# Idle bf16 products around the second layer's maxima, and a wait for weights moved from GpSimd to VectorE

## The chip, the cores and the metric

The kernel runs on one core of one Trainium2 chip. The metric is the device time of one execution in microseconds; lower is better. The engines are TensorE (PE), VectorE (DVE), ScalarE (ACT), GpSimd (POOL) and SyncE (SP, which here only issues DMAs and waits); each runs its own instruction stream in order, and they meet at semaphores.

## What is computed

64 images of 3x96x96 are cut into 36 patches of 16x16 and embedded into 128 channels with a layer norm; 128 text rows are appended, so a sequence has 164 rows of 128. Then two attention layers and a mixture of experts follow:

```
h = concat([tok(x), txt], axis=1)                      # (64, 164, 128)
h = h + attn0(layernorm(h))                            # 8 heads of 16, rotary, biased
x1 = layernorm(layernorm(h)); x = layernorm(h) + attn1(x1)   # 8 heads of 16
x2 = layernorm(x)
gate_v, gate_i = top_k(softmax(x2 @ wr), 2)            # 64 experts, at most 656 rows each
moe = sum over the 2 choices of gate * (gelu(x2 @ w1[e] + b1[e]) @ w2[e] + b2[e])
out = h + x + moe                                      # float32
```

Softmax rows are computed as exp(score - max): the maxima come from a bf16 copy of the scores, the exponentials from float32 scores.

## The kernel before

**Attention.** Images go two at a time, p = 0 and 1, each in four PSUM banks of its own. Work is written in halves: `half(light, heavy)` sets the light work of one image and layer (projection, bf16 `max_scores`, their maxima on DVE, `max_turn` that turns them over for a sum into `qm`) beside the heavy work of the other image (float32 `scores`, exponentials on ACT, `weighted`, normalisation). A tuple such as light = (lp, la, lnum) is image slot, layer (0 the first, 1 the second) and pair number. Four halves make a pair of images, and 32 pairs follow each other in a loop whose order is the same on all engines (`schedule`). PE's order inside a half is written out by hand in its `half`. In a half whose light work is of the second layer (la == 1) PE does `scores`, `out_project`, `scores`, `turn`, `project` (lines 572 and 575), then `max_scores` (line 602) for the two parts of the rows s = 0 and 1, each in two parts i; between s = 0 and s = 1 stands `weighted` (line 621) of the heavy image; `max_turn` (line 611) comes last. `max_scores` for s = 1 waits until DVE has reduced the same banks for s = 0. The next half begins with `scores` (line 562), which wait for `qm`, an addition on DVE (line 1325). ACT copies `qkb` and `qk` out of PSUM behind `project` (lines 836 to 841).

**Experts.** The chosen rows are scattered to per-expert slots in DRAM. Then 228 blocks of 128 rows are worked off in order of the experts, four in a ring (RING), 57 times through a loop. A block is `turn_slots` (line 740), `first_product` (line 747), GELU on ACT (line 893), `second_product` (line 754). DVE does `copy_slots` for the block two ahead (weights out of the ring `wring`, line 1397; turned rows `eT`, line 1400; row numbers, line 1402) and then `results` (line 1407). POOL does `write_rows`: row indices `eu` (line 1050) and an indirect DMA that scatters the results (line 1054). SP loads the weights of one expert after another into a ring of four and counts `weights_ready`. Which expert a block needs stands in small tables (`wait_u`, `now_u`, `soon_u`); each engine that needs one reads four entries into registers once per iteration. Before the change POOL reads `wait_u` (line 1059, with a range check of each entry), waits for `weights_ready` and passes that on to DVE by the semaphore `block_open`:

```python
            def open_block(loaded):
                pool.wait_ge(weights_ready, loaded)
                pool.sem_inc(block_open, 1)
```

POOL opens block 4m+p+3 at the head of `write_rows(m, p)`; DVE waits for it in `copy_slots`.

Of the kernel before, what the change touches and what calls it, by code (L numbers as in the profile page):

```python
# [19 lines left out]
BF16 = mybir.dt.bfloat16  # L20
ALU = mybir.AluOpType
# [35 lines left out]
def program(nc, x, txt, w_tok, b_tok, ln_g, ln_b, moves, ident_d, tri, rope, w_qk0, b_qk0, w_v0, b_v0,  # L57
            w_o0, w_qk1, one_row, w_v1, w_o1, g1, be1, g2, be2, w_r, w1, b1, w2, b2, out):
    with ExitStack() as ctx:
# [3 lines left out]
        def sem(name):  # L63
            return ctx.enter_context(nc.semaphore(name))
# [213 lines left out]

        weights_in = sems("weights_in")
        weights_ready = sem("weights_ready")  # L280
        block_open = sem("block_open")
        rows_in = [sem(f"rows_in{p}") for p in range(RING)]
        number_done = sem("number_done")
        number_used = sem("number_used")
# [203 lines left out]
        def _(pe):  # L488
# [126 lines left out]
            def weighted(p, a, n):  # L615
# [6 lines left out]
                                            pT[p][:, s, 2 * j + g, :], start=(s == 0), stop=(s == 1))  # L622
                ins.then_inc(o_ps[p], 1)

            def out_project(p, a, n):
                pe.wait_ge(oT_ready[p], c2(n, a))
                for t in range(2):
                    for g in range(2):
                        ins = pe.matmul(bank(p, 2, HALF, t * H, (t + 1) * H), oT[p][:, g, t * HALF:(t + 1) * HALF],  # L629
                                        (wo0 if a == 0 else wo1)[:, g, :], start=(g == 0), stop=(g == 1))  # L630
                ins.then_inc(y_ps[p], 1)
# [22 lines left out]
            def half(light, heavy, more=True):  # L654
                lp, la, lnum = light
                if heavy:
                    hp, ha, hn = heavy
                    scores(hp, ha, hn, 0, 0)
                if la == 1:
                    out_project(lp, 0, lnum)  # L660
                    if heavy:
                        scores(hp, ha, hn, 0, 1)
                        scores(hp, ha, hn, 1, 0)
                    if not first(lnum):
                        counts(lp, lnum - 1)
                    if heavy:
                        scores(hp, ha, hn, 1, 1)
                    pe.wait_ge(xh_ready[lp], c2(lnum, 1))
                    turn(lp, 0, xh[lp], xT_ps[lp])
                    project(lp, 1, lnum)  # L670
                    for s in range(2):
                        for i in range(2):
                            max_scores(lp, 1, lnum, s, i)
                        if heavy and s == 0:
                            weighted(hp, ha, hn)
                        if heavy and ha == 0 and not first(hn) and s == 0:
                            turn_rows(hp, hn - 1)
                else:
                    if more:
                        pe.wait_ge(xh_ready[lp], c2(lnum, 0))  # L680
                        if not first(lnum):
                            pe.wait_ge(oT_ready[lp], c2(lnum - 1, 1))
                        turn(lp, 0, xh[lp], xT_ps[lp])
                    if not first(lnum):
                        out_project(lp, 1, lnum - 1)
                    if more:
                        project(lp, 0, lnum)
                        project_partners(lp, lnum)
                    if heavy:
                        scores(hp, ha, hn, 0, 1)  # L690
                        scores(hp, ha, hn, 1, 0)
                    if more:
                        for i in range(2):
                            max_scores(lp, 0, lnum, 0, i)
                    if heavy:
                        scores(hp, ha, hn, 1, 1)
                    if more:
                        for i in range(2):
                            max_scores(lp, 0, lnum, 1, i)
                    if heavy:  # L700
                        weighted(hp, ha, hn)
                        if ha == 0 and not first(hn):
                            turn_rows(hp, hn - 1)
                if heavy and ha == 0 and not first(hn) and la == 1:
                    logits(hp, hn - 1)
                if more:
                    max_turn(lp, la, lnum)
                if heavy and ha == 0 and not first(hn) and la == 0:
                    logits(hp, hn - 1)

# [204 lines left out]
        def _(pool):  # L915
# [121 lines left out]

            pool.wait_ge(choices_zeroed, 16 * (B // 2))
            settled(pool)
            def open_block(loaded):  # L1040
                pool.wait_ge(weights_ready, loaded)
                pool.sem_inc(block_open, 1)  # L1042

            def write_rows(m, p, loaded):
                if loaded is not None:
                    open_block(loaded)
                pool.wait_ge(number_done, m * RING + (p + 1))
                pool.wait_ge(ey_out[p], m * 16 + 16)
                settled(pool)
                pool.tensor_scalar(eu[p][:, :], number[p][:, :], BIG, None, ALU.add).then_inc(number_used, 1)  # L1050
                pool.wait_ge(number_used, m * RING + (p + RING + 1))
                pool.wait_ge(ey_ready, m * RING + (p + 3))
                settled(pool)
                pool.indirect_dma_start(choice_y[:, :], bass.IndirectOffsetOnAxis(ap=eu[p][:, 0:1], axis=0),  # L1054
                                        ey[p][:, :], None, bounds_check=CHOICES - 1, oob_is_err=False
                                        ).then_inc(ey_out[p], 16)

            def needed(n):
                return nc.values_load_multi_w_load_instructions(wait_u[:, bass.ds(n, RING)], [pool.engine],  # L1059
                                                                min_val=1, max_val=E)[1]  # L1060

            last = BLOCKS_MAX // RING - 1
            pool.sem_inc(number_used, RING)
            pool.wait_ge(table_step, 13)
            for loaded in needed(0)[1:]:
                open_block(loaded)
            with pool.Fori(0, last) as it:
                for p, loaded in enumerate(needed(it * RING + RING)):
                    write_rows(it, p, loaded)
            for p in range(RING):  # L1070
                write_rows(last, p, needed(BLOCKS_MAX)[0] if p == 0 else None)

        @block.vector
        def _(dve):
# [276 lines left out]
            def block_tables():  # L1351
# [26 lines left out]
                at = lambda table, o: table[:, o:o + BLOCKS_MAX]  # L1378
                dve.tensor_tensor(chunk, count64[0:1, :], begun, ALU.subtract).then_inc(table_step, 1)
                dve.tensor_scalar(at(expert_u, 3), past, float(E - 1), None, ALU.min)  # L1380
                dve.tensor_scalar(at(wait_u, 1), past, 1.0, float(E), ALU.add, ALU.min)
                dve.tensor_copy(at(now_u, 4), turn_of)
                dve.tensor_copy(at(soon_u, 2), turn_of).then_inc(table_step, 1)
                dve.wait_ge(table_step, 10)
# [6 lines left out]
            block_tables()  # L1391

            def copy_slots(m, p, look):
                dve.wait_ge(block_open, m * RING + (p + 1))
                if not (first(m) and p < 2):
                    dve.wait_ge(h_ps, m * 16 + (4 * p - 4))
                dve.tensor_copy(w1c[p % 2].rearrange("p (f q) -> p f q", f=FC),  # L1397
# [6 lines left out]
            def results(m, p, look):  # L1404
# [2 lines left out]
                dve.tensor_tensor(ey[p][:, :], ps[:, 6 + p % 2, 0:128],  # L1407
                                  b2r[:, bass.ds(look[1], 1), :].rearrange("p o h -> p (o h)"), ALU.add).then_inc(ey_ready, 1)

            block_order(dve, lambda m: list(zip(entries(dve, soon_u, m * RING + RING, RING - 1), entries(dve, now_u, m * RING + RING, RING - 1))),  # L1410
                        copy_slots, lambda m, p, look: None, results)


# [108 lines left out]
```

## Time and profile before

| what | us |
|---|---|
| median of 3 runs | 2899.93 (2898.8 to 2903.09) |
| the profiled execution's own time | 2903.23 |
| its span on the core | 2901.6 |
| PE, DVE, POOL, ACT busy | 2194.4, 1831.2, 1514.7, 1065.5 |
| mean granted TensorE clock | 0.877 of full speed |

Durations come from the one profiled execution; its time is 1.6 us over its span and 3.3 us over the median. Busy times overlap and say nothing of what is on the path. The granted clock of a stretch is a mean of two levels, 1.2 GHz (0.5) and 2.4 GHz (1.0). POOLq and the like stand for an engine's own sequencer (register reads, waits, issuing).

### The profile page before, as it was taken

The page shows a single profiled execution, that of the slowest core. Times are in us where ns is not written, and L with a number is a line of the kernel's source. Part 1 is how long each engine was busy: PE and PEld are TensorE (multiplying, and loading weights), DVE is VectorE, ACT ScalarE, POOL GpSimd, SP SyncE. Part 2 cuts the span into 40 slices and gives each one's busy share as a digit, 9 for nine tenths or more (in the row PEclk, how much of TensorE's full clock was granted, in tenths as well). Part 3 has the DMA queues.
Part 4 walks back from the last instruction along what each step waited for, and adds up shares of the span by engine and source line. Part 5 has one row for each costly group of instructions (what it writes and reads, how often), then busy time and mean ns, then how long its engine had stood idle before and what let it go on. Part 6 is the DMA issues. An engine that isn't in the chain of part 4 may idle for free.

```text
span 2901.6 us, 65107 instructions
## 1 busy us (share of the span) xinstructions
PE 2194.4 (76%) x19022; PEld 1926.0 (66%) x19023; DVE 1831.2 (63%) x5459; ACT 1065.5 (37%) x2544; POOL 1514.7 (52%) x1835
## 2 busy tenths in 40 slices
PE   4548788888888887888888888878866777777750
PEld 3437677767777776777676777767755777777750
DVE  3346777777777777777777777777753444444438
ACT  0013433444344434344433434343333444444430
POOL 0224655655555555555656555555554555555540
PEclk9768888988889888888888889888878999999985
DMA  6960000000000000000000000000013443411117
GB/s 170 202 139 11 17 15 12 12 12 12 17 10 11 11 13 12 12 9 9 10 10 13 8 9 9 9 11 11 8 40 117 150 147 114 123 52 25 26 41 197
DMA packets 182119, 133.00 MB, mean 46 GB/s; under 512 B 43037, under 2 KB 161386, under 8 KB 182089
## 3 DMA queue, kind: packets, MB, share of 16 engines
q10 hardware_dynamic: 89760, 62.00, 9.0%
q1 hardware_dynamic: 55752, 58.56, 6.7%
q0 software_dynamic: 36576, 12.07, 2.2%
q8 instruction: 15, 0.25, 0.0%
q14 instruction: 16, 0.12, 0.0%
HBM read 78.98 MB, written 68.51 MB: 51 GB/s over the span
## 4 chain that ended last, share of the span: by engine, by line
PE 41%; issue 19%; DVE 19%; ACT 7%; POOL 5%; SPq 3%; POOLq 3%; DMA 2%; DVEq 1%; ACTq 0%
PE ps L562 15%; PE ps L621 6%; PE ps L572 6%; PE ps L629 5%; DVE rt L1272 4%; DVE mx L1184 3%; PE ps L602 3%; POOL eu L1050 2%; PE ps L575 2%; PE ps L611 2%; DVE qkb L1280 2%; DVE qm L1325 2%; ACT big L795 2%; ACT qkb L836 2%; POOLq L1059 2%
## 5 line engine op out<-in xcount | busy, mean ns | idle before, releaser
L562 PE MATMUL ps<-qm,keys 128*82 128x164 f32 x4096 | 742.9, 336 | 66.9 <-DVE qm L1325 66.9
L562 PEld LDWEIGHTS ps<-qm,keys 128*82 128x82 f32 x4096 | 633.8, 170 | 98.7 <-issue 58.4
L795 ACT ACTIVATE big<-ps 82x656 f32<-82x656 f32 x512 | 363.3, 709 | 791.9 <-PE ps L562 791.9
L1184 DVE TENSOR_REDUCE mx<-ps 82x4 f32<-82x656 f32 x512 | 411.8, 835 | 126.3 <-PE ps L602 118.0
L998 POOL DMA_INDIRECT slots_x<-x,scu x256 | 366.7, 1433 | 110.8 <-issue 110.8
L893 ACT ACTIVATE big<-ps,b1c 128x128 f32<-128x128 f32 x912 | 260.6, 368 | 356.9 <-PE ps L747 356.7
L1054 POOL DMA_INDIRECT choice_y<-big,eu x228 | 263.1, 1154 | 223.5 <-DVE big L1407 131.5
L747 PE MATMUL ps<-big,keys 128*128 128x128 f32 x1824 | 260.7, 287 | 143.5 <-DVE big L1400 143.1
L747 PEld LDWEIGHTS ps<-big,keys 128*128 128x128 f32 x1824 | 223.4, 193 | 170.2 <-issue 126.2
L1397 DVE COPY keys<-spare 128x512 f32 x228 | 142.6, 625 | 305.2 <-POOLq L1042 260.2
L1017 POOL TENSOR_TENSOR qk<-rt 128x656 f32<-128x656 f32 x64 | 143.8, 2247 | 344.6 <-DVE rt L1272 344.6
L817 ACT ACTIVATE keys<-qk 32x328 f32<-32x328 f32 x512 | 241.8, 472 | 14.1 <-POOL qk L1017 8.1
L754 PE MATMUL ps<-spare,big 128*128 x1824 | 243.0, 277 | 0.1
L754 PEld LDWEIGHTS ps<-spare,big 128*128 128x128 f32 x1824 | 223.1, 193 | 1.2 <-issue 1.0
L602 PE MATMUL ps<-qkb 16*82 16x164 bf16 x2048 | 139.8, 247 | 104.4 <-ACT qkb L836 51.6
L572 PE MATMUL ps<-xhT,wqk 128*128 128x164 f32 x1024 | 175.7, 315 | 38.2 <-ACT xhT L803 37.0
L629 PE MATMUL ps<-wo,oT 128*82 128x128 f32 x1024 | 192.7, 351 | 2.0 <-DVE oT L1288 2.0
L602 PEld LDWEIGHTS ps<-qkb 16*82 16x82 bf16 x2048 | 68.6, 111 | 185.7 <-ACT qkb L836 66.1
L621 PE MATMUL ps<-big,va 82*32 82x164 f32 x4096 | 169.6, 306 | 24.7 <-ACT big L795 24.6
L572 PEld LDWEIGHTS ps<-xhT,wqk 128*128 128x128 f32 x1024 | 150.2, 196 | 51.2 <-ACT xhT L803 47.4
L629 PEld LDWEIGHTS ps<-wo,oT 128*82 128x82 f32 x1024 | 174.8, 215 | 7.3 <-DVE oT L1288 2.4
L960 POOL TENSOR_SCALAR ve<-mv 82x2 f32<-82x2 f32 x64 | 11.9, 185 | 272.9 <-DVE mv L1159 272.9
(174 smaller groups left out, 3491.4 us busy)
## 6 DMA issues: line engine op xcount, KB each, us to landing
spare<-in_w SPq DMA_DIRECT2D x128, 256.0 KB
slots_x<-zeros ACTq DMA_DIRECT2D x4, 5289.0 KB, 48.2
big<-slots_x ACTq DMA_DIRECT2D x228, 64.5 KB
choice_y<-zeros ACTq DMA_DIRECT2D x32, 328.0 KB
store<-in_x SPq DMA_DIRECT2D x64, 108.0 KB
big<-choice_y ACTq DMA_DIRECT2D x16, 320.0 KB
spare<-choice_y ACTq DMA_DIRECT2D x16, 320.0 KB
slots_x<-x,scu POOLq DMA_INDIRECT x256, 4.0
```

The lines of the kernel that those rows point to most:

```text
L562: ins = pe.matmul(bank(p, j, HALF, g * N, (g + 1) * N), keys[p][:, j, g, s * HALF:(s + 1) * HALF], qm[p][:, g, :], start=True, stop=True)
L572: pe.matmul(bank(p, g // 2, 128, (g % 2) * N, (g % 2 + 1) * N), (wqk0 if a == 0 else wqk1)[:, g, :], xhT[p][:, :], start=True, stop=True)
L602: ins = pe.matmul(bank(p, j, HALF, g * N, (g + 1) * N), qkb[p][r:r + HD, g, s * HALF:(s + 1) * HALF], qkb[p][r:r + HD, 2 + g, :], start=Tr ...
L621: ins = pe.matmul(ps[32 * j:32 * j + 32, 4 * p, g * N:(g + 1) * N], va[p][:, s, 4 * g + j, :], pT[p][:, s, 2 * j + g, :], start=(s == 0), ...
L629: ins = pe.matmul(bank(p, 2, HALF, t * H, (t + 1) * H), oT[p][:, g, t * HALF:(t + 1) * HALF], (wo0 if a == 0 else wo1)[:, g, :], start=(g ...
L747: pe.matmul(ps[:, 2 + f, 0:128], w1c[p % 2][:, f * 128:(f + 1) * 128], eT[p % 2][:, :], start=True, stop=True).then_inc(h_ps, 1)
L754: ins = pe.matmul(ps[:, 6 + p % 2, 0:128], hT[p % 2][:, f, :], wring[:, bass.ds(b, 1), F + f * H:F + (f + 1) * H].rearrange("p o h -> p (o ...
L795: act.activation(pT[p][:, s, 4 * half:4 * half + 4, :].rearrange("p (b g) n -> p b (g n)", b=2), R[p][0:HALF, 2 * half:2 * half + 2, 0:2 * ...
L893: act.activation(hT[p % 2][:, f, :], ps[:, 2 + f, 0:128], ACT.Gelu_apprx_tanh, bias=b1c[:, bass.ds(look[0], 1), f]).then_inc(gelu_done, 1)
L998: pool.indirect_dma_start(slots_x[0:SLOTS, :], bass.IndirectOffsetOnAxis(ap=scu[p][:, t, k:k + 1], axis=0), x2[p][:, t, k, :], None, bound ...
L1054: pool.indirect_dma_start(choice_y[:, :], bass.IndirectOffsetOnAxis(ap=eu[p][:, 0:1], axis=0), ey[p][:, :], None, bounds_check=CHOICES - 1 ...
L1184: dve.tensor_reduce(mx[p][:, s, :].rearrange("p (g j r) -> p j g r", g=2, j=4)[:, b:b + 2, :, HD], R[p][0:HALF, b:b + 2, 0:2 * N].rearrang ...
```

## The change

Two edits. First, `idle_products(p, count)` issues products of the identity with zeros, 128 columns by 512, in bf16, into bank 3 of an image's PSUM, whose content nobody reads before it is written anew. In a half with light work of the second layer: two behind `project`, and, with a heavy image, two behind `weighted`, one behind the first and two behind the second `max_scores` of s = 1, two behind `max_turn`. In a half with light work of the first layer: one behind `weighted` and one behind `max_turn`. Second, `block_open` goes: DVE itself reads `wait_u` (shifted by one place) and waits for `weights_ready` in `copy_slots`; POOL's loop has `write_rows` alone.

```diff
+            def idle_products(p, count):
+
+                for _ in range(count):
+                    pe.matmul(bank(p, 3, 128, 0, 512), ident[:, :].bitcast(BF16)[:, 0:128],
+                              zeros[:, :].bitcast(BF16)[:, 0:512], start=True, stop=True)
...
                     project(lp, 1, lnum)
+                    idle_products(lp, 2)
                     for s in range(2):
                         for i in range(2):
                             max_scores(lp, 1, lnum, s, i)
+                            if heavy and s == 1:
+                                idle_products(hp, 1 + 1 * i)
                         if heavy and s == 0:
                             weighted(hp, ha, hn)
+                            idle_products(hp, 2)
...
                     if heavy:
                         weighted(hp, ha, hn)
+                        idle_products(hp, 1)
...
                     max_turn(lp, la, lnum)
+                    if heavy:
+                        idle_products(hp, 2 if la == 1 else 1)
...
-            def open_block(loaded):
-                pool.wait_ge(weights_ready, loaded)
-                pool.sem_inc(block_open, 1)
-
-            def write_rows(m, p, loaded):
-                if loaded is not None:
-                    open_block(loaded)
+            def write_rows(m, p):
...
-            pool.wait_ge(table_step, 13)
-            for loaded in needed(0)[1:]:
-                open_block(loaded)
-            with pool.Fori(0, last) as it:
-                for p, loaded in enumerate(needed(it * RING + RING)):
-                    write_rows(it, p, loaded)
-            for p in range(RING):
-                write_rows(last, p, needed(BLOCKS_MAX)[0] if p == 0 else None)
+            with pool.Fori(0, BLOCKS_MAX // RING) as it:
+                for p in range(RING):
+                    write_rows(it, p)
...
-                dve.tensor_scalar(at(wait_u, 1), past, 1.0, float(E), ALU.add, ALU.min)
+                dve.tensor_scalar(at(wait_u, 2), past, 1.0, float(E), ALU.add, ALU.min)
...
             def copy_slots(m, p, look):
-                dve.wait_ge(block_open, m * RING + (p + 1))
+                dve.wait_ge(weights_ready, look[2])
...
+            def needed(m):
+                return nc.values_load_multi_w_load_instructions(
+                    wait_u[:, bass.ds(m * RING + RING, RING)], [dve.engine], min_val=1, max_val=E)[1]
+
+            block_order(dve, lambda m: list(zip(entries(dve, soon_u, m * RING + RING, RING - 1),
+                                                entries(dve, now_u, m * RING + RING, RING - 1), needed(m))),
                         copy_slots, lambda m, p, look: None, results)
```

## Rows read from the trace of the kernel before

**Rows 1.** The page's chain that ended last, shares of the span by engine.

```profile
PE 41%; issue 19%; DVE 19%; ACT 7%; POOL 5%; SPq 3%; POOLq 3%; DMA 2%; DVEq 1%; ACTq 0%
```

**Rows 2.** Stretches: from:to, length, busy by engine, PEclk, DMA share, GB/s.

```profile
290.00:2150.00 1860.00, 1541.37 (x13970) 1334.06 (x13968) 1352.52 (x3869) 750.33 (x1513) 1076.99 (x1272) 0.87 0.05 11
2190.00:2806.00 616.00, 473.58 (x3852) 444.93 (x3852) 254.79 (x905) 260.44 (x909) 334.57 (x448) 1.00 0.31 90
```

**Rows 3.** Stretches of eight halves from `max_turn` to `max_turn`; their sum.

```profile
1126.65:1142.37 15.72, 12.17 (x124) 10.11 (x123) 11.25 (x40) 7.95 (x18) 10.69 (x13) 0.95 0.04 8
...
1174.01:1186.99 12.98, 11.79 (x121) 10.09 (x118) 10.10 (x20) 5.13 (x11) 7.78 (x11) 1.00 0.00 0
...
1202.71:1220.22 17.51, 13.10 (x111) 11.49 (x112) 12.27 (x46) 7.39 (x16) 8.44 (x11) 0.79 0.06 12
1220.22:1235.16 14.94, 13.78 (x115) 12.14 (x115) 11.23 (x25) 4.30 (x8) 8.66 (x10) 0.80 0.08 19
...
sum 122.88, PE 101.94 PEld 88.19 DVE 89.51 ACT 49.56 POOL 71.13; mean PE 12.74 PEld 11.02 DVE 11.19 ACT 6.20 POOL 8.89
```

**Rows 4.** Timeline of PE, 1140 to 1180 us: start, length, instructions, [idle before <-releaser].

```profile
1143.86 2.45 PE L562 MATMUL ps<-qm,keys 128*82 128x164 f32 x8 [0.68 <-DVE qm L1325]
...
1174.01 0.51 PE L611 MATMUL ps<-ident,mx 82*128 82x82 f32 x4
1175.23 1.31 PE L562 MATMUL ps<-qm,keys 128*82 128x164 f32 x8 [0.71 <-DVE qm L1325]
```

**Rows 5.** Timeline of PE in a half with second-layer light work.

```profile
1192.53 0.19 PE L648 MATMUL ps<-ohs,trib 82*82 82x64 bf16 x1
...
1192.67 0.20 PE L652 MATMUL ps<-ohs,allb 82*82 82x64 bf16 x1
...
1197.85 0.34 PE L602 MATMUL ps<-qkb 16*82 16x164 bf16 x4 [0.81 <-ACT qkb L836]
...
1202.71 0.54 PE L611 MATMUL ps<-ident,mx 82*128 82x82 f32 x2 [1.05 <-DVE mx L1184]
```

**Rows 6.** Chain in the expert stage, 2619 to 2642 us: start, length, what.

```profile
2624.82 0.32 POOLq L1059
...
2625.86 0.15 POOLq L1059
...
2626.52 0.53 POOL eu L1050
...
2634.06 0.25 POOL eu L1050
...
2636.99 0.54 POOL eu L1050
```

**Rows 7.** Timeline of all engines in the expert stage.

```profile
2629.28 1.06 PE L747 MATMUL ps<-big,keys 128*128 128x128 f32 x8
2629.68 0.29 DVE L1407 TENSOR_TENSOR big<-ps,big 128x128 f32<-128x128 f32 x1 [0.73 <-PE ps L754]
...
2630.23 0.63 DVE L1397 COPY keys<-spare 128x512 f32 x1 [0.27 <-PE ps L747]
...
2630.29 1.51 POOL L1054 DMA_INDIRECT choice_y<-big,eu  x1 [0.96 <-DVE big L1407]
...
2630.78 0.28 DVE L1400 COPY big<-ps 128x128 f32<-128x128 f32 x1
...
2631.20 1.16 PE L747 MATMUL ps<-big,keys 128*128 128x128 f32 x8
2631.50 0.29 DVE L1407 TENSOR_TENSOR big<-ps,big 128x128 f32<-128x128 f32 x1 [0.38 <-PE ps L754]
...
2632.97 1.05 POOL L1054 DMA_INDIRECT choice_y<-big,eu  x1 [0.90 <-POOL eu L1050]
...
2633.06 0.62 DVE L1397 COPY keys<-spare 128x512 f32 x1 [1.26 <-POOLq L1042]
```

**Rows 8.** Timeline of DVE in the half of rows 5: the last two maxima.

```profile
1201.07 1.58 DVE L1184 TENSOR_REDUCE mx<-ps 82x4 f32<-82x656 f32 x2 [0.98 <-PE ps L602]
```

More of the change, by code:

```diff
@@ L280, in program @@
         weights_ready = sem("weights_ready")
-        block_open = sem("block_open")
         rows_in = [sem(f"rows_in{p}") for p in range(RING)]
@@ L1056, in write_rows @@
                                         ).then_inc(ey_out[p], 16)
[L1058 to L1062, printed above, removed]
             pool.sem_inc(number_used, RING)
-            pool.wait_ge(table_step, 13)
-            for loaded in needed(0)[1:]:
-                open_block(loaded)
-            with pool.Fori(0, last) as it:
-                for p, loaded in enumerate(needed(it * RING + RING)):
-                    write_rows(it, p, loaded)
-            for p in range(RING):
-                write_rows(last, p, needed(BLOCKS_MAX)[0] if p == 0 else None)
+            with pool.Fori(0, BLOCKS_MAX // RING) as it:
+                for p in range(RING):
+                    write_rows(it, p)
         @block.vector
@@ L1408, in results @@
                                   b2r[:, bass.ds(look[1], 1), :].rearrange("p o h -> p (o h)"), ALU.add).then_inc(ey_ready, 1)
-            block_order(dve, lambda m: list(zip(entries(dve, soon_u, m * RING + RING, RING - 1), entries(dve, now_u, m * RING + RING, RING - 1))),
+            def needed(m):
[3 more added lines that the diff above has]
+                                                entries(dve, now_u, m * RING + RING, RING - 1), needed(m))),
                         copy_slots, lambda m, p, look: None, results)
```

## The prediction

> **What bounds the kernel now.** I read the views in this order: the page's chain of waits, the stretches by stage, the stretches of single halves with the granted clock, the timelines of the halves, then the timeline and chain of the expert stage. Over the whole run TensorE (PE) carries 41% of the chain, "issue" 19%, VectorE (DVE) 19%, GpSimd (POOL) 5% and its sequencer POOLq 3% [rows 1]. Two stages hold 2476 of 2901.6 us: attention, 1860 us at a mean granted clock of 0.87, and the experts, 616 us at 1.00 [rows 2]. The idle products belong to the first, the moved wait to the second.
>
> In attention the halves repeat in a pattern of eight, two pairs of images in 122.88 us, four halves of each layer. Same work, different clock: a first-layer half takes 12.98 us when the clock is 1.00 throughout and as long as 14.94 at 0.80. A second-layer half takes 15.72 us at 0.95 and as long as 17.51 at 0.79 [rows 3]. The clock has two levels, 1.2 and 2.4 GHz, and a mean is a mix of them. Eight score instructions take 2.45 us at the low level and 1.31 at the high one, in the same place behind the same wait for DVE [rows 4]; so the low level costs the chain, it is not hidden. The excess over halves of 12.98 and 15.72 is 122.88 - 4 x (12.98 + 15.72) = 8.08 us in two pairs, 4.04 us in one, and over 32 pairs 129 us. That is all the clock can give back.
>
> What does PE do before the clock falls? In the second-layer half the maxima are thin work: four short K=16 products after 0.81 us of idle and, later, 1.05 us of idle before `max_turn` [rows 5]. The longest halves are that of the second layer and the one behind it [rows 3].
>
> In the expert stage four blocks take 10.47 us (from one late `eu` to the next) [rows 6], 57 times, 597 us; the other 19 us of the 616 are start and waits for weights. The cycle runs through POOL. DVE's copy of the weights sits idle 1.26 us before it starts, with POOL's `block_open` as releaser [rows 7]. POOL opens a block only after it has issued the scatter of the block four before, so DVE and PE go at POOL's pace. And once in four blocks POOL reads its table: from 2624.82 to 2626.01, with `eu` starting only at 2626.52 [rows 6].
>
> **The change, part by part.** A pair gets 22 idle products: nine in each second-layer half, two in each first-layer half; some 700 in all. One streams 512 bf16 columns. The five bf16 products of `counts`, 64 columns each, start 35 ns apart (0.14 us from first to last) [rows 5]; eight times that is 0.28 us, an upper bound since part of the 35 ns is fixed. At 2.4 GHz a column per tick would be 0.21 us (an estimate), the lower. I take 0.24.
>
> Seven of the nine are covered in the second layer. Two behind `project` (0.48 us) lie in the 0.81 us wait for ACT's `qkb`. One between the last two maxima lies beside a DVE reduction of some 0.8 us (1.58 for two [rows 8]). Two after them lie in the 1.05 us before `max_turn`, and two after `max_turn` in the 0.68 to 0.71 us before `scores`, which wait for DVE's `qm` [rows 4, 5]. If the cover were gone each costs its 0.24, and at the low level double, which still nearly fits. The two behind `weighted` are not covered: DVE already waits 0.98 us for the score products queued behind them [rows 8], so the last maxima, `max_turn`, `qm` and the next `scores` all come 0.48 us later. In a first-layer half the one behind `weighted` delays `max_turn`, which starts with no idle before it [rows 4], by 0.24; the one after it lies in the 0.71 us wait. On the path per pair: 2 x 0.48 + 2 x 0.24 = 1.44 us, 46 us in 32 pairs. Nothing of DVE, ACT or a DMA is moved; the products write a bank that is free at that point and queue on PE alone.
>
> What the clock gives back lies between nothing and 129 us. I take all of it: the added products stand in just the stretches that precede the low level, nine times 0.24 = 2.2 us of full-width work in a half where PE idles 0.81 + 1.05 us around the maxima. Net: 129 - 46 = 83 us.
>
> The Trainium skill (TensorE: Matmul & The Clock Gate, section "HAM oscillation — how this bites in real kernels") lays the fall of the clock to long waits that leave PE idle between bursts of products. By that rule idles of at most 1.05 us would not bring it down, idle products would have nothing to prevent, and this part would be a loss of its price. The rows disagree: the clock falls here with no longer idle than that. I go by the rows.
>
> In the expert stage POOL loses the table read, the wait for weights and the increment; its scatters and `eu` stay. DVE loses the wait for `block_open` and gains the wait for weights at the same place, and a third table read in each four blocks, with four range checks that its other two reads do not have. Cost of that read: POOL's same read takes 1.19 us, some 1.3 with the step to the next instruction [rows 6]. DVE's two reads with the loop's end cost 1.56 - 0.55 = 1.01 us: `results` to weight copy takes 0.55 us inside the loop body (2629.68 to 2630.23) and 1.56 across its end (2631.50 to 2633.06) [rows 7]. Behind the reads in DVE's queue stand the weight copy, the copy of `eT` and `results`; PE waits for `eT`. Count from a start of `results`: copy at 1.56 + 1.3 = 2.86, `eT` 0.55 later at 3.41, its end (0.28) at 3.69, PE's first product 0.14 later at 3.83; without reads PE starts at 1.52 (2629.68 to 2631.20). Bubble 2.31 us. PE's own pace is 1.92 us a block (2629.28 to 2631.20) [rows 7], so four blocks take 4 x 1.92 + 2.31 = 9.99 us.
>
> POOL alone would need 1.09 + 0.25 + 0.90 = 2.24 us a block (scatter to `eu`, `eu`, idle up to the next scatter) [rows 6, 7], 8.96 for four; it no longer sets the pace. Bounds for four blocks are thus 8.96, if DVE's reads are hidden, and 10.47. I take 9.99, built from the nearest rows: 0.48 x 57 = 27 us, less 2 for weight waits that grow when blocks come sooner: 25 us.
>
> The sum against this execution's own 2903.2 us (span 2901.6): 2903 - 83 - 25 = 2795. The median of the runs is 3.3 us lower, so 2792; I say 2793.
>
> **Rivals.** (a) The clock falls on half as often: the gain is 64 us, and products at the low level cost double there, price about 60; with the experts' 25 the time is 2875. For it: a product behind `weighted` is too late for a fall decided during the maxima. Against: the stretch that falls holds several products.
>
> (b) The clock does not answer to the idle products at all. They multiply zeros, and only a run shows whether such work counts. Place: the four positions behind `weighted` in a pair. Price 46 us, about 57 with a quarter of the time at the low level; 2903 + 57 - 25 = 2935. It decides once less than about 33 us of the 129 comes back. The Trainium skill's rule above ends on the same side. Against: the low level follows thin work, and this work is full width.
>
> (c) In the experts DVE's reads are hidden because POOL no longer ties it and it may run ahead: 8.96 us for four, (10.47 - 8.96) x 57 = 86, some 80 after weights; 2740. Against: `eT` for a block is needed one block later, so PE has no store of work over 2.3 us.
>
> (d) POOL stays the bound. A scatter that starts 0.06 us after DVE's weight copy takes 1.51 us, one that starts 0.09 before it 1.05 [rows 7]: 0.46 more. Four such in an iteration give 8.96 + 1.84 = 10.8 us, slower than now by 0.3 x 57 = 19; with the clock's gain 2840, and 2820 at no change. The Trainium skill (SBUF — State Buffer, section "Who interferes with whom") says that such a DVE copy and GpSimd exclude each other and the first to start keeps the port; the trace agrees with 1.51 against 1.05. Against: one scatter in four collides now.
>
> **How the numbers follow.** Forecast (2775 to 2820) 0.55, (a) 0.15, (b) 0.10, (c) 0.11, (d) 0.09. The range 2735 to 2875 holds the forecast, (c), (d) and half of (a), and leaves (b) and the worse half of (a) out. Only (b), and the worst of (a), end slower: 0.11. Within 0.2% (6 us, about what a measurement here tells from no change) 0.03. Faster 0.86.
>
> **What would show it.** Right: the attention stage's mean clock rises from 0.87 towards 1.00, the pattern of eight shrinks from 122.88 to near 117.5 us with no half over 16.5 us; expert iterations near 10.0 us, POOL idle before its scatters, DVE's weight copy waiting only for weights. Wrong: clock still near 0.87 with halves longer by 0.24 to 0.5 us (b); low stretches left behind second-layer halves (a); iterations at 9 us (c) or still above 10.4 with scatters of 1.5 us (d). If the price of an idle product is over 0.28 us, the gaps do not cover the seven, and the net is smaller than I say.

## The result, and the profile after

| | before | after |
|---|---|---|
| median of 14 runs each, us | 2898.7 (2896.03 to 2904.65) | 2863.57 (2850.81 to 2893.48) |
| ratio, 95% interval | | 0.9881 (0.9861 to 0.99) |
| profiled execution, its span | 2903.23, 2901.6 | 2873.76, 2871.9 |
| mean granted clock | 0.877 | 0.923 |
| attention, first `max_turn` to last | 1953.4 | 1935.8 |
| experts, first weight copy to last | 620.7 | 612.8 |

The change made the kernel 35 us faster: the side and the range of the forecast hold, but 108 us were forecast. Of the 29.7 us that the span lost, attention gave 17.7 and the experts 7.9; the rest is an earlier start (3.2), the stretch between the two stages (2.7) and a tail longer by 1.9. The runs after also lie 43 us apart, those before 9.

The chain of the page after, to be read against [rows 1]: PE and "issue" gave up share, POOL and DVE's sequencer (DVEq) took it.

```profile
PE 38%; DVE 21%; issue 15%; POOL 9%; DVEq 6%; ACT 5%; SPq 3%; DMA 2%; ACTq 1%; POOLq 0%
```

The two stages after (columns as in [rows 2]): the clock in attention rose from 0.87 to 0.95, not to 1.00, and in the experts it went from 1.00 to 0.98.

```profile
290.00:2122.00 1832.00, 1629.67 (x14531) 1273.61 (x14530) 1342.72 (x3838) 740.99 (x1500) 1069.18 (x1261) 0.95 0.05 11
2163.00:2776.00 613.00, 467.74 (x3836) 447.42 (x3836) 257.39 (x906) 261.20 (x905) 316.81 (x447) 0.98 0.31 91
```

Eight halves after, cut at `max_turn` as in [rows 3]. A pair is four of them: first layer beside second, two of the second layer, and a fourth with first-layer light work again.

```profile
549.67:564.18 14.51, 13.78 (x119) 11.70 (x118) 10.10 (x20) 4.67 (x9) 6.57 (x9) 0.86 0.00 0
564.18:581.45 17.27, 15.33 (x133) 11.31 (x131) 11.51 (x40) 7.99 (x18) 11.91 (x14) 0.89 0.05 10
581.45:597.91 16.46, 14.28 (x122) 10.82 (x121) 11.83 (x46) 7.08 (x15) 7.21 (x11) 0.91 0.06 15
597.91:612.01 14.10, 12.51 (x117) 10.17 (x118) 11.14 (x26) 4.51 (x9) 8.74 (x11) 1.00 0.10 24
612.01:625.08 13.07, 12.13 (x119) 10.15 (x118) 10.30 (x20) 5.10 (x10) 7.72 (x10) 1.00 0.00 0
625.08:641.19 16.11, 13.89 (x132) 10.65 (x130) 11.06 (x40) 7.78 (x18) 10.74 (x14) 1.00 0.04 9
641.19:657.11 15.92, 13.25 (x120) 9.68 (x120) 12.09 (x46) 7.29 (x16) 8.24 (x11) 1.00 0.07 16
657.11:672.60 15.49, 13.77 (x117) 10.76 (x118) 11.33 (x26) 4.94 (x9) 10.03 (x12) 0.91 0.10 22
sum 122.93, PE 108.94 PEld 85.25 DVE 89.36 ACT 49.36 POOL 71.18; mean PE 13.62 PEld 10.66 DVE 11.17 ACT 6.17 POOL 8.90
```

Two things are seen here. Low stretches are left: this pattern sums to 122.93 us, no less than the 122.88 before; over the whole stage (31.75 pairs from the first to the last `max_turn`) a pair takes 60.97 us against 61.53 before. And the four halves at 1.00 throughout sum to 13.07 + 16.11 + 15.92 + 14.10 = 59.20 us: the fourth, with the same light work as the first, takes 1.03 us longer though the clock is full.

Where the clock fell in the half from 564.18 us (timeline of PE after): the two idle products behind `project` still last 0.60 us together; the next pair lasts 0.92 and the last 1.04, so the fall lies at the second pair. Before it PE did thin work: the K=16 products of the maxima after short waits for ACT, and `weighted` with 32 columns of weights.

```profile
574.08 0.60 PE L627 MATMUL ps<-zeros,ident 128*128 128x512 bf16 x2
...
575.05 0.34 PE L601 MATMUL ps<-qkb 16*82 16x164 bf16 x4 [0.37 <-ACT qkb L848]
...
576.07 0.34 PE L601 MATMUL ps<-qkb 16*82 16x164 bf16 x4 [0.68 <-ACT va L853]
576.33 1.32 PE L620 MATMUL ps<-big,va 82*32 82x164 f32 x32
577.59 0.92 PE L627 MATMUL ps<-zeros,ident 128*128 128x512 bf16 x2
...
580.09 1.04 PE L627 MATMUL ps<-zeros,ident 128*128 128x512 bf16 x2
```

Between the first and the last `max_turn` the granted clock falls 29 times after the change, 80 times before. Of the 29 falls 21 lie in second-layer halves. The other eight lie in the fourth half, about where `weighted` starts, behind the K=16 maxima of the first layer and a short wait; the nearest idle products ahead are some 12 us earlier, behind `max_turn`. Before the change no fall lay in that half. Its `weighted` takes 1.32 us at the full clock (610.53 us) and, where the clock fell,

```profile
669.86 2.42 PE L620 MATMUL ps<-big,va 82*32 82x164 f32 x32 [0.38 <-ACT big L807]
```

What the fourth half waits for at full clock, by the timeline of DVE: `rs` of the next image, which POOL works out (1.77 us after the change), and `xm`, for which the light image's products wait, stands behind that in DVE's queue. In the kernel before, at the low clock (0.80 [rows 3]), the same place in DVE's timeline shows PE late by another 0.49 us when DVE comes to `xm`, so PE set the time there:

```profile
1226.18 0.42 DVE L1176 TENSOR_TENSOR xm<-ps,xin 82x256 f32<-82x256 f32 x1 [0.49 <-PE ps L629]
```

And after the change, with `xm` behind the wait and no wait for PE:

```profile
1399.10 0.60 DVE L1161 TENSOR_SCALAR xh<-hin,mv,rs 82x128 f32<-82x128 f32 x2 [1.77 <-POOL rs L965]
1399.62 0.41 DVE L1172 TENSOR_TENSOR xm<-ps,xin 82x256 f32<-82x256 f32 x1
```

The experts after, all engines, around the head of an iteration, to be read against [rows 7]. Four blocks take 2735.01 - 2724.88 = 10.13 us, and POOL's scatters last 1.05 in the mean, none near the 1.51 of [rows 7].

```profile
2721.81 0.29 DVE L1403 TENSOR_TENSOR big<-ps,big 128x128 f32<-128x128 f32 x1 [0.67 <-PE ps L766]
...
2724.88 0.61 DVE L1393 COPY keys<-spare 128x512 f32 x1 [2.78 <-issue]
...
2725.82 1.16 PE L759 MATMUL ps<-big,keys 128*128 128x128 f32 x8 [2.24 <-DVE big L1396]
...
2726.83 1.06 POOL L1060 DMA_INDIRECT choice_y<-big,eu  x1 [1.25 <-DVE big L1403]
...
2735.01 0.61 DVE L1393 COPY keys<-spare 128x512 f32 x1 [2.78 <-issue]
```

The chain of waits through that head shows what the 2.78 us are: the new read of four table entries (0.34), and behind it four range checks, one every 0.28 us. For 1.5 us DVE's sequencer works on nothing but line 1407.

```profile
2723.16 0.34 DVEq L1407
...
2723.53 0.19 DVEq L1407
...
2723.81 0.19 DVEq L1407
...
2724.09 0.18 DVEq L1407
...
2724.37 0.18 DVEq L1407
```

### The profile page after: what moved, and what is told of

The parts are those of the page before. It is cut to its first block, busy times and chain, and to the rows that moved or that the text cites. A ratio compares the mean times of both kernels' runs of the same rounds, so it can differ in the third digit from the quotient of the medians.

```text
span 2871.9 us, 66295 instructions
## 1 busy us (share of the span) xinstructions
PE 2287.6 (80%) x19725; PEld 1869.2 (65%) x19726; DVE 1832.1 (64%) x5459; ACT 1064.3 (37%) x2544; POOL 1496.6 (52%) x1834
## 4 chain that ended last, share of the span: by engine, by line
PE 38%; DVE 21%; issue 15%; POOL 9%; DVEq 6%; ACT 5%; SPq 3%; DMA 2%; ACTq 1%; POOLq 0%
PE ps L561 7%; PE ps L759 5%; PE ps L620 5%; PE ps L766 4%; DVE rt L1268 4%; PE ps L571 4%; POOL slots_x L1010 3%; PE ps L627 3%; PE ps L601 3%; DVEq L1407 2%; POOL rs L965 2%; DVE qkb L1276 2%; DVE stat L1150 2%; ACT big L807 2%; PE ps L634 2%
## 5 line engine op out<-in xcount | busy, mean ns | idle before, releaser
L561 PE MATMUL ps<-qm,keys 128*82 128x164 f32 x4096 | 672.8, 315 | 25.9 <-DVE qm L1321 24.4
L561 PEld LDWEIGHTS ps<-qm,keys 128*82 128x82 f32 x4096 | 579.8, 158 | 85.8 <-issue 57.5
L1060 POOL DMA_INDIRECT choice_y<-big,eu x228 | 239.8, 1052 | 288.7 <-DVE big L1403 133.6
L627 PE MATMUL ps<-zeros,ident 128*128 128x512 bf16 x703 | 260.6, 434 | 0.0
L601 PE MATMUL ps<-qkb 16*82 16x164 bf16 x2048 | 167.3, 255 | 88.6 <-ACT va L853 43.5
L601 PEld LDWEIGHTS ps<-qkb 16*82 16x82 bf16 x2048 | 80.2, 115 | 214.0 <-ACT qkb L848 55.6
L620 PE MATMUL ps<-big,va 82*32 82x164 f32 x4096 | 178.4, 317 | 24.7 <-ACT big L807 24.6
L620 PEld LDWEIGHTS ps<-big,va 82*32 82x32 f32 x4096 | 123.9, 113 | 54.2 <-ACT big L807 36.6
```

What stands on the lines that cost most here:

```text
L561: ins = pe.matmul(bank(p, j, HALF, g * N, (g + 1) * N), keys[p][:, j, g, s * HALF:(s + 1) * HALF], qm[p][:, g, :], start=True, stop=True)
L601: ins = pe.matmul(bank(p, j, HALF, g * N, (g + 1) * N), qkb[p][r:r + HD, g, s * HALF:(s + 1) * HALF], qkb[p][r:r + HD, 2 + g, :], start=Tr ...
L620: ins = pe.matmul(ps[32 * j:32 * j + 32, 4 * p, g * N:(g + 1) * N], va[p][:, s, 4 * g + j, :], pT[p][:, s, 2 * j + g, :], start=(s == 0), ...
L627: pe.matmul(bank(p, 3, 128, 0, 512), ident[:, :].bitcast(BF16)[:, 0:128], zeros[:, :].bitcast(BF16)[:, 0:512], start=True, stop=True)
```

## The experiments

**Each part alone.** The first run has the idle products without the moved wait, the second the moved wait without the idle products.

```diff
--- before
+++ e1_idle_only
+            def idle_products(p, count):
...
+                    idle_products(lp, 2)
...
+                        idle_products(hp, 2 if la == 1 else 1)
```

> The kernel before with the idle products alone; the expert stage is untouched. Theory: nearly all of the gain is the clock's, so 2868 to 2878 us against 2899 before, expert iterations still 10.48 us. Rival (the expert stage gave its forecast 25 us and the products only some 10): 2885 to 2892 us.

Measured: 2879.93 us, 2 us above the theory's range, ratio 0.9915 (0.9875 to 0.9956); clock in attention 0.94.

```diff
--- before
+++ e2_wait_only
-                dve.wait_ge(block_open, m * RING + (p + 1))
+                dve.wait_ge(weights_ready, look[2])
...
+            def needed(m):
```

> The kernel before with the moved wait alone; no idle products. Theory: four blocks take 10.13 us as in the changed kernel instead of 10.48, and waits for weights eat more than half of that: 2886 to 2893 us, attention as before (pattern of eight halves 122.88 us). Rival (forecast): 2874 us.

Measured: 2897.08 us, ratio 0.9987 (0.9972 to 1.0002). The experts' steady iteration went from 10.48 to 10.13 us as in the full change, yet the time differs by 4 us, by the interval at most 8 and perhaps by nothing; theory and rival both expected more. Most of the gain thus comes from the idle products. No effect of one part on the other is seen: 21 and 4 us beside 35 for both, with intervals that overlap.

**More idle products in hidden places.** If the clock answers to such work, and the forecast failed because low stretches are left, more of it where PE waits anyway should end them.

```diff
--- after
+++ e4_more_hidden
-                    idle_products(lp, 2)
+                    idle_products(lp, 3)
...
+                            if heavy and s == 0 and i == 0:
+                                idle_products(hp, 2)
...
                     if heavy:
+                        pe.wait_ge(exp_done[hp], c8(hn, ha, 1, 0))
+                        idle_products(hp, 2, 1)
                         weighted(hp, ha, hn)
```

> The changed kernel with more idle products where PE waits anyway: three instead of two behind the projection, two between the first two maxima of the second layer, and in the first-layer half two ahead of the weighted product. Theory (low-clock stretches that are left cost some 1.5 us a pair): they vanish, pairs take 59.3 us, attention clock 0.98 or more, 2815 to 2835 us. Rival (what is left is the price of the products, not the clock): no gain, 2860 to 2890 us.

Measured: 2830.17 us, ratio 0.9754 (0.9737 to 0.977), and runs within 8 us of each other. A whole pair of this kernel, four halves:

```profile
1022.24:1035.40 13.16, 12.44 (x121) 10.27 (x121) 10.30 (x20) 5.11 (x10) 7.74 (x10) 1.00 0.00 0
1035.40:1051.51 16.11, 14.26 (x134) 10.86 (x133) 11.07 (x40) 7.71 (x18) 10.39 (x13) 1.00 0.04 8
1051.51:1067.44 15.93, 13.69 (x122) 9.88 (x124) 12.11 (x46) 7.29 (x16) 8.53 (x12) 1.00 0.07 15
1067.44:1081.75 14.31, 12.81 (x118) 10.28 (x120) 11.13 (x26) 4.61 (x9) 8.95 (x11) 1.00 0.10 23
```

The clock is 1.00 from 290 to 2050 us and never falls between the first and the last `max_turn`, and attention takes 1891.1 us, 44.7 less than after the change and 62.3 less than before. So low stretches were left by the change, and they cost 45 us. Which of the three added places ended them was not separated.

**The products on the path taken out.** The same kernel without the products behind `weighted`, the four positions that the prediction priced.

```diff
--- e4_more_hidden
+++ e5_hidden_alone
                             weighted(hp, ha, hn)
-                            idle_products(hp, 2)
...
                         weighted(hp, ha, hn)
-                        idle_products(hp, 1)
```

> The kernel with more hidden idle products, without the ones behind the weighted product (two in a second-layer half, one in a first-layer half). Theory (those delay the last maxima by 0.38 us a second-layer half and some 0.1 a first-layer half, and the hidden ones alone hold the clock): pairs of 58.4 to 58.8 us instead of 59.5, 2800 to 2815 us. Rival (they are needed against the fall): low stretches come back and the time is 2835 us or more.

Measured: 2808.76 us, ratio 0.9683 (0.9651 to 0.9716).

```profile
534.20:547.26 13.06, 12.31 (x123) 10.22 (x120) 10.10 (x20) 5.13 (x11) 7.79 (x10) 1.00 0.00 0
547.26:562.99 15.73, 13.91 (x131) 10.66 (x131) 11.26 (x40) 7.89 (x18) 10.64 (x13) 1.00 0.04 9
562.99:578.39 15.40, 13.25 (x119) 9.76 (x122) 12.11 (x46) 7.30 (x16) 7.95 (x11) 1.00 0.06 15
578.39:593.02 14.63, 12.59 (x117) 10.13 (x118) 11.05 (x25) 4.39 (x8) 9.26 (x11) 1.00 0.11 25
```

A pair falls from 59.51 to 58.82 us: 0.69 us a pair is what those products cost, over some 32 pairs 22 us, as the medians say (21.4). The halves of the second layer give back 0.38 and 0.53, while the fourth half takes 0.32 more: it does not go at PE's pace. The clock stays at 1.00 without them, so they were not needed.

**What holds the fourth half.** In DVE's queue the residual sum (`xm`) is put ahead of the normalisation that waits for POOL's `rs`.

```diff
--- e4_more_hidden
+++ e6_sum_first
-                        normalize_image(heavy[0], heavy[2] + 1)
                     if not first(lnum):
                         add_residual(lp, 1, lnum - 1)
                         statistics(2, lp, lnum - 1, xm)
+                    if next_image:
+                        normalize_image(heavy[0], heavy[2] + 1)
```

> The kernel with more hidden idle products, and on DVE in the first-layer halves the residual sum and its statistics ahead of the normalization of the next image, which waits for GpSimd. Theory (at the full clock the fourth half of a pair is bound by that wait, 14.3 us, not by PE): it falls to 13.2 to 13.5 us, pairs to some 58.5, and the time to 2795 to 2810 us. Rival (the fourth half is bound elsewhere, or the late normalization delays the next half as much): 59.5 us a pair, 2825 to 2840 us.

Measured: 2797.36 us, ratio 0.9641 (0.9602 to 0.9679). The first three halves stay as they were and the fourth falls from 14.31 to 13.13 us, the length of the first.

```profile
538.10:551.25 13.15, 12.43 (x121) 10.27 (x120) 10.30 (x20) 5.09 (x10) 7.74 (x10) 1.00 0.00 0
...
583.29:596.42 13.13, 12.56 (x118) 10.26 (x120) 11.12 (x26) 4.61 (x9) 8.96 (x11) 1.00 0.12 26
```

So the fourth half at full clock was held by DVE's queue waiting for POOL, 1.18 us a pair or 37 us; the medians differ by 33.

**Does it count what the products are, or only that PE is busy?** The same idle products with 16 rows and 32 columns of weights, still 512 columns long, so PE is busy as long for each.

```diff
--- after
+++ e3_thin
-                    pe.matmul(bank(p, 3, 128, 0, 512), ident[:, :].bitcast(BF16)[:, 0:128],
-                              zeros[:, :].bitcast(BF16)[:, 0:512], start=True, stop=True)
+                    pe.matmul(bank(p, 3, 32, 0, 512), ident[0:16, :].bitcast(BF16)[:, 0:32],
+                              zeros[0:16, :].bitcast(BF16)[:, 0:512], start=True, stop=True)
```

> The changed kernel, its idle products cut to 16 rows and 32 columns of weights; each still streams 512 columns, in the same places. Theory (the clock answers to how much of the array works, which is why the thin products of the maxima let it fall): each still costs 0.22 us, the clock stays near the 0.87 of the kernel before, and the time is 2895 to 2935 us. Rival (any product that keeps PE busy holds the clock): like the changed kernel, 2850 to 2890 us, mean clock 0.92.

Measured: 3005.13 us, ratio 1.0349 (1.0316 to 1.0383): the direction of the theory, but 70 us above its range. Attention from 290 to 2050 us in this kernel, and below it a line of PE's timeline:

```profile
290.00:2050.00 1760.00, 1637.70 (x13123) 1259.12 (x13121) 1225.85 (x3483) 676.34 (x1358) 964.97 (x1142) 0.85 0.05 11
```

```profile
1389.51 1.03 PE L627 MATMUL ps<-zeros,ident 16*32 16x512 bf16 x2
```

PE is busy for 1637.70 of 1760 us and the clock is 0.85, below that of the kernel before. The same window in the changed kernel, which differs by this edit alone, and then in the kernel with more idle products of full width (e4):

```profile
290.00:2050.00 1760.00, 1567.27 (x13943) 1225.07 (x13942) 1289.67 (x3683) 710.03 (x1438) 1025.61 (x1209) 0.94 0.05 11
290.00:2050.00 1760.00, 1573.83 (x14456) 1221.70 (x14632) 1320.56 (x3769) 728.36 (x1474) 1055.55 (x1243) 1.00 0.05 12
```

Both are less busy, at a higher clock; a part of the 1637.70 is itself due to the low level, at which work takes longer. Products that only occupy PE did not hold the clock here, and as many of full width did in good part: what they use of the array made the difference. Rows and columns were cut together, so which of them counts stays open. At the low level two thin products take 1.03 us, as full ones do, no longer fit into the waits of PE, and add their price to a clock that gives nothing back.

**The range checks.** DVE reads the same table, without the four checks; a maximum with 1 keeps what is waited for positive.

```diff
--- after
+++ e7_no_checks
-                    wait_u[:, bass.ds(m * RING + RING, RING)], [dve.engine], min_val=1, max_val=E)[1]
+                    wait_u[:, bass.ds(m * RING + RING, RING)], [dve.engine], min_val=1, max_val=E,
+                    skip_runtime_bounds_check_because="the table is clamped on the chip")[1]
...
+                    dve.reg_alu(r, v, 1, ALU.max)
```

> The changed kernel with DVE's table of needed weights read without its four range checks (a maximum with 1 on the register in their place). Theory (DVE's table reads set the pace of the expert stage, as the prediction had it): four blocks take 9.3 to 9.6 us instead of 10.13, and 2825 to 2845 us. Rival (GpSimd's scatters or PE set it): 10.0 to 10.13 us and 2860 to 2866 us.

Measured: 2816.15 us, ratio 0.9719 (0.9702 to 0.9737). The timeline of DVE: weight copies at the head of two iterations.

```profile
2658.53 0.61 DVE L1393 COPY keys<-spare 128x512 f32 x1 [1.76 <-issue]
...
2667.65 0.62 DVE L1393 COPY keys<-spare 128x512 f32 x1 [1.77 <-issue]
```

The idle time at the head falls by 1.02 us and the iteration by 1.01, from 10.13 to 9.12; first weight copy to last takes 553.9 us instead of 612.8. Iteration and time fell further than the theory had it. The medians differ by 47 us; the stage, which the spread of attention does not touch, by 58.9. The moved wait was worth 4 us with the checks; without them its part would be some 50 to 60 us more, a sum over runs, since it was not run without checks and without idle products.

**Late hand-over of the weights?** DVE waits for SP's word that weights are there, 60.0 us in 28 waits from 2190 to 2600 us. SP gives that word for a load only after it has issued the next, behind a wait of its own. In this run it gives it at once.

```diff
--- after
+++ e9_early_landed
                     load_weights(m + 1, b)
-                    if b:
-                        landed(m + 1, b - 1)
-                    else:
-                        landed(m, RING - 1)
+                    landed(m + 1, b)
```

> The changed kernel, where SP counts an expert's weights as ready as soon as they have landed, instead of after it has waited for the next ring slot to come free and issued that slot's load. Theory (the waits for weights, some 38 us over 56 steady iterations of 10.13, come from the late hand-over and ate the expert stage's gain): those waits shrink to under 15 us, 2830 to 2845 us against 2864 for the changed kernel. Rival (they are the transfer itself or a slot that comes free late): 2855 to 2870 us.

Measured: 2938.4 us, ratio 1.0103 (1.0061 to 1.0145): slower than the kernel before, and outside both ranges. The waits of SP after the change, and then in this run (up to 2700 us, since the stage is longer):

```profile
SPq L331 <- DVE big L1403: 195.9, 54, 15.0
SPq L457 <- DMA big<-in_b: 8.5, 11, 3.5
```

```profile
SPq L457 <- DMA big<-in_b: 180.8, 60, 3.8
SPq L331 <- DVE big L1400: 80.9, 12, 11.5
```

DVE's waits for that word, in the same order:

```profile
DVE keys L1393 <- SPq L457: 60.0, 28, 2.8
```

```profile
DVE keys L1390 <- SPq L457: 110.9, 29, 5.0
```

SP now sits out every transfer before it issues the next; loads no longer overlap, and DVE's wait for weights grows from 60.0 to 110.9 us. The expert stage takes 665.4 us instead of 612.8, so 53 of the 75 us between the medians are its own; attention, whose code is the same, differs by 13 between the two executions. PE's clock was also lower in the experts, 0.89 from 2190 to 2600 us; what that cost is not separated. An early word saves nothing in this form: the order that makes it late is also what lets two loads run at once. Whether the late word costs something in the changed kernel the run does not tell, since it took the overlap away with it.

**All that helped, together.** Hidden products alone, the sum first, no checks; and the same with the early word.

```diff
--- e5_hidden_alone
+++ e8_all
-                        normalize_image(heavy[0], heavy[2] + 1)
...
+                    if next_image:
+                        normalize_image(heavy[0], heavy[2] + 1)
...
+                    skip_runtime_bounds_check_because="the table is clamped on the chip")[1]
...
+                    dve.reg_alu(r, v, 1, ALU.max)
```

> All together: hidden idle products alone, the residual sum first on DVE, and the table of needed weights without range checks. If the parts add up (2830 with hidden products; -25 for the positions behind the weighted product, -30 for the sum, -48 for the checks): 2725 to 2745 us. If the low clock comes back because the halves are shorter: 2760 us or more.

Measured: 2707.78 us, ratio 0.9328 (0.9299 to 0.9357), 156 us less than after the change and 17 below the range of the sum, which took the checks at 48 us. Its fourth half and the pair's sum:

```profile
575.28:588.66 13.38, 12.31 (x117) 10.09 (x118) 11.16 (x25) 4.37 (x8) 9.27 (x10) 1.00 0.12 28
sum 57.55, PE 51.79 PEld 40.74 DVE 44.60 ACT 24.69 POOL 35.62; mean PE 12.95 PEld 10.19 DVE 11.15 ACT 6.17 POOL 8.91
```

57.55 us a pair is what the prediction took for a pair at full clock without any price (122.88/2 - 4.04 = 57.40), reached by other edits; the experts' iteration is 9.12.

```diff
--- e8_all
+++ e10_all_early
                     load_weights(m + 1, b)
-                    if b:
-                        landed(m + 1, b - 1)
-                    else:
-                        landed(m, RING - 1)
+                    landed(m + 1, b)
```

> All of the improvements together (hidden idle products alone, the residual sum first, no range checks) with the early hand-over as well. Theory: iterations of 9.1 us with waits for weights under 15 us instead of some 35, 2680 to 2695 us against 2708 without. Rival: 2700 to 2710 us.

Measured: 2765.24 us, ratio 0.9536 (0.9517 to 0.9555), 57 more than without it and outside both ranges. The expert stage takes 607.9 us instead of 551.5: the early word costs 56 us there, much as in e9 (53).

## Why the prediction was too large

The time lies in the range and on the forecast side, but the gain is a third of the forecast one. By the prediction's own steps, in the profiled executions:

| term | forecast | measured | too much by |
|---|---|---|---|
| pair at full clock, price included | 57.40 + 1.44 = 58.84 us | 59.20 us | 0.36 x 31.75 = 11 us |
| low stretches left in a pair | 0 | 1935.8/31.75 - 59.20 = 1.77 us | 56 us |
| experts | -25 us | -7.9 us | 17 us |
| start, between stages, tail | 0 | -4.0 us | -4 us |

The sum is 80 us; the forecast of 108 stood against 29.7 in this execution, 78 apart. The other 2 come mostly from the pattern of [rows 3], whose pair of 61.44 us is a little shorter than that of the whole stage (61.53).

**"I take all of it" failed.** That the clock answers to full-width idle work was right: 0.87 became 0.95 and e4 shows 1.00. Rival (b), no answer, is out. But nine products in a second-layer half did not end the falls. The argument against rival (a), that the stretch which falls holds several products, does not hold: the clock fell between the products, among the short K=16 work and `weighted`. In the fourth half, with eight of the 29 falls, no product stood near ahead of the place where the clock fell. Something like (a) is what happened; that its 2875 us came within 2 of this execution's 2873.76 is luck, since (a) counted 25 us for the experts that did not come. Ended by e4, this was worth 45 of the 56 us; the rest is nearly what e4's own added products cost, (59.51 - 59.20) x 31.75 = 10 us.

**The base of 12.98 us for every first-layer half failed.** The price came out smaller than the sum had it, and hid the error. In the pair at full clock the halves take 13.07, 16.11, 15.92 and 14.10, against a forecast with price of 13.22, 16.20, 16.20 and 13.22: three are shorter, and the fourth is longer by 0.88. That half was never seen at full clock before (14.94 at 0.80 [rows 3]). I took its whole excess for the clock's, but under it lay DVE's wait for POOL; e6 shows it, by removing it. By its 1.18 us a pair, some 37 of the 129 us that "the clock can give back" were not the clock's. That leaves 92; e5, whose products are hidden, took 1953.4 - 1867.7 = 85.7 us off the stage.

**The price** was 0.69 us a pair in e4, not 1.44 (e5). Where other work of PE follows two products at once it starts 0.44 us after the first of them (640.03 to 640.47 us), so 0.22 each, in the range I gave. What was wrong is that all four positions delay the path: the fourth half has slack to DVE. That seven of nine are covered held: without the two behind `weighted` the second-layer halves take 15.73 and 15.40 us (e5), no more than the 15.72 they were based on.

**The experts' iteration** was nearly right: 10.13 for 9.99. The head from `results` to the weight copy took 2721.81 to 2724.88 = 3.07 us, where 2.86 were summed; PE started 4.01 after `results`, where 3.83 were. The read of DVE is not hidden, so rival (c) fell; scatters last 1.05 us and POOL waits for DVE (1.25 us before the scatter at 2726.83), so (d) fell. **The "less 2 for weight waits" failed.** From the first copy of the first iteration to that of the last, 56 iterations took 608.8 us before and 605.7 after. At the steady pace they would take 56 x 10.48 = 586.9 and 56 x 10.13 = 567.3: what is over grew from 21.9 to 38.4, which took 16.5 of the 19.6 us. (The other 4.8 of the stage's 7.9 us were gained in the last iteration.) I put this down to waits for weights alone, and the sum had no term for the clock in the experts, 1.00 before [rows 2]. It fell six times there, four of them in iterations without any wait for weights. The three of these iterations that were longest at the low level (from 2279, 2533 and 2656 us) took 2.63, 1.62 and 1.49 us over the pace, 5.7 together. One of them, the next at full clock, and what PE did as the clock fell:

```profile
2532.90:2544.65 11.75, 9.51 (x70) 9.32 (x69) 4.55 (x18) 4.87 (x17) 5.71 (x8) 0.85 0.11 26
2544.65:2554.80 10.15, 7.87 (x71) 7.68 (x70) 4.60 (x18) 4.58 (x17) 5.70 (x8) 1.00 0.11 23
```

```profile
2540.37 2.06 PE L759 MATMUL ps<-big,keys 128*128 128x128 f32 x8 [2.25 <-DVE big L1396]
```

PE had waited 2.25 us at the head, where DVE reads the table; at the full clock the same product takes 1.16 us (2725.82). Most heads with this wait show no fall. So at least 5.7 of the 16.5 us were the clock, and at most some 11 the weights. Why their waits grew is not settled: e9 removed the late word, but the overlap of the loads with it; a word given early with the overlap kept, or a deeper ring, was not tried.

**The rule that spoke against the change.** The Trainium skill (TensorE: Matmul & The Clock Gate, section "HAM oscillation — how this bites in real kernels") lays falls to long idle stretches. The runs do not bear it out as the only cause: the clock fell in attention with PE waits of 0.37 and 0.68 us, did not fall in e4, and was lowest in e3 with PE the busiest. My "idles of at most 1.05 us" was too low: in the kernel before, the other second-layer half waits longer ahead of `max_turn`,

```profile
1159.34 0.81 PE L611 MATMUL ps<-ident,mx 82*128 82x82 f32 x4 [1.67 <-DVE mx L1184]
```

but in the half from 1126.65 us the clock fell at 1140.8, and the longest wait of PE up to there was 0.81 us.

## What to carry to other kernels

A stage that runs partly at a low clock hides other waits under the slow engine: take as base for "full clock" a stretch of exactly the same work at full clock, and where there is none, look for what the other engines' queues wait for in it. Here idle products of full width, in the first-layer halves also ahead of the thin work, held the clock at 1.00 (e4), and those of 16 rows and 32 columns did not (e3). Put such products only where the engine waits anyway (e5), find the stretches that are still low, in every kind of half, and see that none is left before you judge them. When a wait is moved to another engine, count the register reads and range checks that come with it: here four checks took 1.01 of the 1.36 us that the move could give in an iteration (10.48 to 9.12).

## What was not expected of the hardware

- The clock in attention went down, not up, with idle products of 16 rows and 32 columns (0.85 and 3005.13 us); with full ones in the same places it was 0.94 (2863.57 us), with more of those 1.00 (2830.17 us). PE was busiest in the first.
- A range check on a value read into one of DVE's registers takes 0.28 us; four of them are 1.0 us in each iteration of four blocks and 58.9 us of the expert stage (612.8 to 553.9).
- In the experts, where the clock was 1.00 before, it fell six times after the change, four of them in iterations without a wait for weights.
- The runs after the change lie 43 us apart (14 runs), those before 9 (14 runs, with more falls of the clock), those of e4 8 (4 runs, with none). What sets the spread is not shown.
- Waiting for each load of weights before the next is issued cost the expert stage 53 us (612.8 to 665.4, e9) and 56 us (551.5 to 607.9, e10).
